# Sixteen-head attention with folded, split score products rewritten as paired 64-row products of plain fp32

### Which function is being tuned?

```python
# per core: x (256, 128), ctx (512, 96); HEADS = 16, D_HEAD = 64, INNER = 1024, SCALE = 1 / 8
def _attention(x, ctx, wq, wk, wv, wo, bo):
    q = (x @ wq).reshape(B, S, HEADS, D_HEAD).transpose(0, 2, 1, 3)
    k = (ctx @ wk).reshape(B, T, HEADS, D_HEAD).transpose(0, 2, 1, 3)
    v = (ctx @ wv).reshape(B, T, HEADS, D_HEAD).transpose(0, 2, 1, 3)
    attn = jnp.einsum('bhid,bhjd->bhij', q, k) * SCALE
    attn = jax.nn.softmax(attn, axis=-1)
    out = jnp.einsum('bhij,bhjd->bhid', attn, v)
    return out.transpose(0, 2, 1, 3).reshape(B, S, INNER) @ wo + bo

n = _layer_norm(h, ln1_g, ln1_b)
h = h + _attention(n, n, wq1, wk1, wv1, wo1, bo1)                                   # "self0", 256 keys
h = h + _attention(_layer_norm(h, ln2_g, ln2_b), context, wq2, wk2, wv2, wo2, bo2)  # "cross0", 512 keys
```

### What does the change do?

The folded weights, the splits of t and x, and the split of the first values' weights are gone. Two neighbouring heads (a pair, 128 columns of a weight) have their queries and keys projected in plain fp32 into the one bank X, from where ScalarE copies them to the chip's memory; the queries' weights are scaled by 1/8 on GpSimd. The scores of the pair are plain fp32 products over 64 rows: one head's operands lie on partitions 0 to 63, the other's on 64 to 127, and the program alternates the two. Four banks of scores (the three and the chain's bank Y) serve two pairs of units; the probabilities' ring grows from 3 to 4. The loop over units becomes a loop over steps of two units, and in cross0 a step is one block of queries for both heads. The chains' steps between the units are placed anew, the context and audio products move from Y to X, and the filler products before later steps become fp32 ones of 128 columns.

```diff
+        SCORE_BANKS = (SC[0], SC[1], SC[2], Y)
...
-            def fold(layer, half, i, bank):
-
-                width = (D, C)[layer]
-                rows = slice(E0 * i, E0 * i + E0)
-                for jj in range(4):
-                    last = nc.tensor.matmul(bank[:, jj * width:(jj + 1) * width], fold_q[layer][half][rows, jj, :],
-                                            fold_k[layer][half][rows, jj, 0:width], start=True, stop=True)
-                return last
...
+            def project_self(key, pair):
+
+                half, cols = pair // 4, slice(P * (pair % 4), P * (pair % 4) + P)
+                pe.wait_ge(sem["query_weights_scaled"], (1, 2, 2, 2, 3, 3, 3, 3)[pair])
+                pe.wait_ge(sem["wk1a_loaded" if half == 0 else "wk1b_loaded"], 16)
+                fill_bank(key)
+                nc.tensor.matmul(X[:, 0:S], first_weights["wq1"][half][:, cols], xz[:, 0:S], start=True, stop=True)
+                fills(nc.tensor.matmul(X[:, S:2 * S], first_weights["wk1"][half][:, cols], xz[:, 0:S], start=True, stop=True), key)
+
+            def project_keys(key, pair):
+
+                fill_bank(key)
+                fills(nc.tensor.matmul(X[:, :], part["wk2"][:, P * pair:P * (pair + 1)], ctx_t[:, :], start=True, stop=True), key)
+
+            def project_queries(key, pair):
+
+                fill_bank(key)
+                fills(nc.tensor.matmul(X[:, 0:S], part["wq2"][:, P * pair:P * (pair + 1)], xz[:, 0:S], start=True, stop=True), key)
...
-                if ph.name == "self0":
-                    last = three_products(X[0:D, 0:S], (m_hi[:, h, :], m_lo[:, h, :]), (x_hi[0][:, :], x_lo[0][:, :]))
-                else:
-                    last = nc.tensor.matmul(X[0:C, 0:S], m2[:, h, :], xz[:, 0:S], start=True, stop=True)
-                last.then_inc(sem["attention_t"], 1)
...
-            def scores(ph, u):
-                h, part, s = u // ph.per_head, u % ph.per_head, ph.s
-                n = ph.at("scores", u)
-                bank_free(SCORES_FREED, n - 3)
-
-                pe.wait_ge(sem["attention_t_lo"], ph.at("t_lo", h + 1))
-                bank = SC[n % 3]
-                right = (x_hi[s], x_lo[s]) if ph.name == "self0" else (ctx_hi[s][0:C, :], ctx_lo[s][0:C, :])
-                for k, qb in enumerate(range(QB) if ph.per_head == 1 else (part,)):
-                    out, q = bank[:, k * S:k * S + ph.keys], slice(qb * P, (qb + 1) * P)
-                    last = three_products(out, (t_hi[0:ph.t_rows, h % 2, q], t_lo[0:ph.t_rows, h % 2, q]),
-                                          (right[0][:, :], right[1][:, :]))
-                last.then_inc(sem["attention_scores"], 1)
...
+            def pair_scores(ph, step):
+
+                pair, blocks = (step, range(QB)) if ph.per_head == 1 else (step // 2, (step % 2,))
+                for of in "kq":
+                    key = projection_key(ph, pair, of)
+                    pe.wait_ge(sem[bank_read(key)], FILL[key])
...
+                if step >= 2:
+
+                    pe.wait_ge(sem["attention_exp"], ph.at("exp", 2 * step - 2))
+                queries, keys_of = pair_operands(ph, pair)
+                for n, qb in enumerate(blocks):
+                    for i in range(2):
+                        rows = slice(E0 * i, E0 * i + E0)
+                        last = nc.tensor.matmul(SCORE_BANKS[(2 * step + i) % 4][:, n * S:n * S + ph.keys],
+                                                queries[rows, qb * P:(qb + 1) * P], keys_of[rows, :], start=True, stop=True)
+                        if n == len(blocks) - 1:
+                            last.then_inc(sem["attention_scores"], 1)
...
+                for step in range(ph.steps):
+                    if step + 1 < ph.steps:
+                        pair_scores(ph, step + 1)
+                    for u in (2 * step, 2 * step + 1):
+                        turn_probs(ph, u)
+                    for content in ph.projections(step):
+                        project(ph, content)
+                    g = ph.ends_group(step)
                     if g is not None:
                         head_outputs(ph, g)
...
+            def projected_copy(key, readers):
+
+                act.wait_ge(sem[filled(key)], FILL[key])
+                act.wait_ge(sem["attention_scores"], readers)
+                copy(projected_tile(key), projected_bank(key)).then_inc(sem[bank_read(key)], 1)
...
+                for step in range(ph.steps):
+                    turned_copy(ph, 2 * step)
+                    if step + 1 < ph.steps:
+                        exps(ph, 2 * step + 2)
+                    for content in ph.projections(step):
+                        project(ph, content)
+                    if step + 1 < ph.steps:
+                        exps(ph, 2 * step + 3)
...
-            def t_low(ph, h):
-
-                dve.wait_ge(sem["attention_t_hi"], ph.at("t_hi", h + 1))
-                low_part(t_lo[0:ph.t_rows, h % 2, :], X[0:ph.t_rows, 0:S],
-                         t_hi[0:ph.t_rows, h % 2, :]).then_inc(sem["attention_t_lo"], 1)
...
+            def scale_queries(pack, cols):
+
+                pool.wait_ge(sem[f"{pack}_loaded"], 16)
+                tile = part[pack][:, cols]
+                signal(nc.gpsimd.tensor_scalar(tile, tile, E0 ** -0.5, None, ALU.mult), "query_weights_scaled")
```

More of the change, by code:

```diff
@@ L112, in freed, with head_of, projections, ends_group @@
         return [("attention_exp", self.at("exp", u + 1)) for u in range(self.units)], []
+    def head_of(self, u):
+        return (u, 0) if self.per_head == 1 else (2 * (u // 4) + u % 2, u // 2 % 2)
+    def projections(self, step):
+        if self.name == "self0":
+            return ("qk0", "v0", "qk1", "v2") if step is None else (f"qk{step + 2}",) if step + 2 < PAIRS else ()
+        if self.name == "cross0":
+            if step is None:
+                return "q0", "k1"
+            pair = (step + 1) // 2 + 1
+            return (f"{'qk'[step % 2]}{pair}",) if pair < PAIRS else ()
+        return ()
     def at(self, what, n):
         return self.before[what] + n
[L118 to L125, removed]
+    def ends_group(self, step):
+        return step // self.per_head - 1 if step % self.per_head == 0 and step else None
+MAKE = {"self0": lambda: Attention("self0", "turned", S),
+        "cross0": lambda: Attention("cross0", "turned", T),
         "self2": lambda: Attention("self2", "shifted", S),
@@ L133 @@
 STEPS = {
-    "start": "stats hat ln1 split v0 v2 f2 f3 ctx v1 v3 bo1",
-    "fold2": "f0 f1 f2 f3",
+    "start": "stats hat ln1 ctx v1 v3 bo1",
     "audio": "audio astats ahat audio_t",
[1 row of a table removed]
[1 row of a table added]
     "mid0": "wo stats hat ln2",
@@ L170 @@
          "mid2": {"stats": "m2"}, "mid3": {"stats": "m3"}}
-SPLITS = {"start": {"split": "ln1"}}
 def steps_of(name, first=None, last=None):
@@ L243 @@
 NORM = {}
-SPLIT = {}
 def bank_name(key):
     chain, s, content = key
+    if chain == "self0" and content[0] == "v":
+        return "third" if content == "v0" else "chain"
+    if chain in ("self0", "cross0", "audio") or chain == "start" and content != "ln1":
+        return "spare"
     if chain == "values2":
-        return "spare" if content in ("w0", "w2", "w4", "w6") else "aside"
+        return "spare" if content in ("w0", "w2", "w4", "w6", "k0") else "aside"
     if chain in ("keys2", "keys3"):
@@ L277, in enter, with fill @@
 def enter():
-    for table in (PLAN, SCORES_FREED, TURNED_FREED, PHASES, FILL, NORM, SPLIT):
+    for table in (PLAN, SCORES_FREED, TURNED_FREED, PHASES, FILL, NORM):
         table.clear()
-    fills = dict.fromkeys(("chain", "spare", "aside", "beside", "first", "second"), 0)
+    fills = dict.fromkeys(("chain", "spare", "aside", "beside", "first", "second", "third"), 0)
+    def fill(key):
+        fills[bank_name(key)] += 1
+        FILL[key] = fills[bank_name(key)]
     norms = {0: 0, 1: 0}
@@ L292, in enter @@
         PLAN.append(planned(pieces))
[L293 to L312, removed]
+        for content in PHASES[phase].projections(None) if phase else ():
+            fill((phase, 0, content))
+        at = 0
+        for step in range(PHASES[phase].steps if phase else ALONE_UNITS):
+            for content in PHASES[phase].projections(step) if phase else ():
+                fill((phase, 0, content))
+            while at < len(PLAN[-1]) and PLAN[-1][at][0] <= step:
+                chain, s, name = PLAN[-1][at][1]
+                at += 1
+                for content in (name,) * (name in FILLS[chain]) + MORE_FILLS.get((chain, name), ()):
+                    fill((chain, s, content))
+                if name in NORMS.get(chain, {}):
+                    norms[s] += 1
+                    NORM[chain, s, NORMS[chain][name]] = norms[s]
 IDLE_PRODUCTS = {
@@ L378, in program @@
         early_at, late_at = 0, 0
-        for name in ("fold1a", "wv1a", "fold1b", "wv1b"):
+        for name in EARLY_PACKS:
             rows, width, _ = PACKS[name]
```

(138 more changed lines are left out.)

252 lines of the change are left out of this document (91 added, 161 removed), and 4 rows, old and new, of tables (IDLE_PRODUCTS, STEPS).

### Where does the old version spend its time?

How to read it: one execution, slowest core, us unless ns; L and a number is a source line. 1 busy time by engine, 2 the same in 40 slices (tenths; PEclk the granted TensorE clock), 3 DMA queues, 4 the chain that set the end, 5 groups by cost and what they waited for, 6 DMA issues and landing times.

```text
span 306.6 us, 5669 instructions; the slowest of 8 cores (303.1 to 306.6 us)
## 1 busy us (share of the span) xinstructions
PE 272.9 (89%) x2056; PEld 199.1 (65%) x2056; DVE 178.5 (58%) x454; ACT 180.6 (59%) x440; POOL 32.9 (11%) x63
## 2 busy tenths in 40 slices
PE   5879987899899999998989889898987998879985
PEld 4768876767587777775877476564754555665653
DVE  2346887432576666665346676984784776263512
ACT  2365755551376666664362337797447878759582
POOL 3460019100300000000100020000000000000300
PEclk9799999799999999999999999799977999999999
DMA  6996000000000000000000000000000000000000
GB/s 156 276 350 205 8 1 0 2 0 0 3 0 1 2 0 2 1 1 2 0 2 0 0 2 1 0 2 3 0 0 2 0 2 3 0 0 3 2 0 19
DMA packets 2381, 8.08 MB, mean 26 GB/s; under 512 B 241, under 2 KB 1106, under 8 KB 2098
## 3 DMA queue, kind: packets, MB, share of 16 engines
q1 hardware_dynamic: 2354, 7.72, 8.5%
HBM read 7.59 MB, written 0.13 MB: 25 GB/s over the span
## 4 chain that ended last, share of the span: by engine, by line
PE 69%; ACT 12%; DVE 11%; issue 4%; DMA 2%; POOL 1%; SPq 0%; DVEq 0%; ACTq 0%; POOLq 0%
PE turned L555 7%; PE heads_out L1065 7%; PE turned L961 5%; PE scores L940 4%; PE scores L512 3%; PE scores L513 3%; PE chain_bank L645 3%; PE scores L514 3%; PE scores L572 3%; DVE nmax L1943 3%; PE heads_out L975 2%; PE queries_m L915 2%; ACT query_masks L1146 2%; PE chain_bank L550 2%; PE chain_bank L555 2%
## 5 line engine op out<-in xcount | busy, mean ns | idle before, releaser
L1943 DVE TENSOR_REDUCE nmax<-scores 128x1 f32<-128x512 f32 (+1 forms) x96 | 65.1, 685 | 20.9 <-PE scores L514 10.4
L1414 ACT ACTIVATE probs<-scores,nmax 128x256 f32<-128x256 f32 (+1 forms) x64 | 36.5, 575 | 3.0 <-DVE nmax L1943 3.0
L572 PE MATMUL scores<-wv_hi 128*128 128x512 f32 x116 | 32.6, 411 | 0.0
L555 PE MATMUL turned<-first,probs 128*128 128x128 f32 x192 | 29.5, 276 | 0.7 <-ACT probs L1414 0.5
L1434 ACT ACTIVATE probs_t<-turned 128x512 f32<-128x512 f32 x48 | 26.6, 596 | 4.2 <-PE turned L961 3.2
L555 PEld LDWEIGHTS turned<-first,probs 128*128 128x128 f32 x192 | 23.4, 142 | 5.7 <-ACT probs L1414 1.7
L1065 PE MATMUL heads_out<-probs_t,values 128*64 128x256 f32 x192 | 24.3, 387 | 1.9 <-issue 1.9
L572 PEld LDWEIGHTS scores<-wv_hi 128*128 128x128 f32 x116 | 20.5, 189 | 4.4 <-issue 0.7
L1146 ACT ACTIVATE t_hi<-queries_m 128x256 fp32r<-128x256 f32 (+1 forms) x32 | 12.2, 382 | 17.4 <-PE queries_m L514 9.1
L1146 ACT ACTIVATE query_masks<-scores 32x128 fp32r<-32x128 f32 x64 | 17.1, 267 | 7.2 <-PE scores L555 6.7
L2064 POOL TENSOR_TENSOR rstd<-var_eps,minus_half 128x2 f32<-128x2 f32 (+1 forms) x7 | 5.5, 792 | 145.9 <-DVE var_eps L1537 145.9
(11 more groups left out here) (300 smaller groups left out, 574.8 us busy)
## 6 DMA issues: line engine op xcount, KB each, us to landing
kept<-kept_dram SPq DMA_DIRECT2D x1, 1536.0 KB, 24.5
kept<-kept_dram SPq DMA_DIRECT2D x1, 1024.0 KB, 16.9
rows<-rows_dram SPq DMA_DIRECT2D x1, 960.0 KB, 12.9
keys<-fold_dram SPq DMA_DIRECT2D x1, 896.0 KB, 14.3
keys<-late_dram SPq DMA_DIRECT2D x1, 528.0 KB, 11.5
values<-fold1a_dram SPq DMA_DIRECT2D x1, 512.0 KB, 5.6
values<-fold1b_dram SPq DMA_DIRECT2D x1, 512.0 KB, 7.4
late<-late_dram SPq DMA_DIRECT2D x1, 384.0 KB, 17.3
```

The source lines that it names most:

```text
L555: return nc.tensor.transpose(out, in_, ident)
L572: nc.tensor.matmul(SC[2][:, :], split["wv1"][0][:, 0:128], split["wv1"][0][:, 512:1024], start=True, stop=True)
L1414: last = nc.scalar.activation(out, src, ACT.Exp, bias=nmax[:, h * QB + qb:h * QB + qb + 1], accum_out=sums[:, qb, h:h + 1])
L1943: nc.vector.tensor_reduce(nmax[:, at:at + width], src, AX.X, ALU.max, negate=True).then_inc(sem["attention_max"], 1)
```

### How fast was the old version?

| what | before |
|---|---|
| median of 3 runs (lowest to highest) | 310.74 us (309.03 to 312.32) |
| profiled execution, its own time | 308.46 us |
| its span on the slowest core | 306.6 us (all cores 303.1 to 306.6) |
| TensorE matmul (PE) busy | 272.9 us (89%) |
| VectorE (DVE) busy | 178.5 us (58%) |
| ScalarE (ACT) busy | 180.6 us (59%) |
| GpSimd (POOL) busy | 32.9 us (11%) |
| chain that ended last | PE 69%, ACT 12%, DVE 11%, issue 4%, DMA 2% |

### What was expected?

The prediction took TensorE as cross0's limit, with ScalarE close after the change, and self0 as less tightly filled. From 310.7 us it took 2 for cross0, 12.5 for self0 and 1 for the start: about 296 us, range 285 to 310.

### Faster or slower?

New time over old: 0.9535, so faster.

The changed kernel takes 295.75 us (294.55 to 296.89, 4 runs) against 310.72 us for the kernel before (4 runs); the ratio is 0.9535, with a 95% interval of 0.9465 to 0.9605. It is faster, by 15 us.

The account below looks back on a forecast made before the run.

Parts of the forecast that it names:

- Folds in self0: Self0: the change takes the folds out, some 6.5 us of TensorE with the 64-row products shown and the first values' split.
- Dropping the split of t from the wait between projection and scores: Self0: the split of t leaves this wait; part of the 12.5 us forecast there, with no size of its own.
- Self0 at 44 us, 12.5 less: Self0, 56.6 us before: about 5.3 us a pair with waits for bank X, plus 2 for extras, gives 44 us.
- The sum itself: Self0 after the change: ScalarE needs about 4.3 us a pair, mostly exponentials, and TensorE about 4.1.
- The start, put at 1 us: Start of the kernel: without folds ahead of the first scores it gives perhaps 1 us.
- Cross0, forecast to give 2 us: Cross0: 4 us less on TensorE over eight pairs, counted as 2 because ScalarE comes close to the limit.
- the sum of 7.2 us a pair: Cross0: a pair falls from about 7.7 to 7.2 us if 64-row halves overlap, with scores at about 1.9.
- the 0.5 us that the forecast counted as gain: Cross0: 0.5 us less per pair of heads on TensorE, 4 us over eight pairs.
- The strongest way to the other side: 64-row halves don't overlap, cross0 takes 8 us more, self0's serial loop gives back only 5: 314 us.
- The 8.7 us that was forecast for a pair: Cross0, in the strongest way to the other side: a pair's time if the 64-row halves don't overlap.

### Why was the prediction right in its time, and where its steps missed?

The main cause of the gain is that the folds of the weights are gone. With only the folds and their copies left out of the kernel before, and the split score products kept, it took 299.54 us against 310.07, a ratio of 0.9664; the whole change has 0.9535. So the folds account for about 3.4 of 4.65 percentage points, 10.5 of 15.0 us by the medians. With the low part of t left out as well, the output product after cross0 comes 134.2 us after the start, where the changed kernel has it at 134.0 and the kernel before at 147.2 (sums of the stages' medians). The forecast was 296 us and the measurement is 295.75, but this closeness is in part luck: the 12.5, 1 and 2 us that were forecast for self0, the start and cross0 came out as 10.7, 2.3 and 0.2, 13.2 instead of 15.5, and what is left lies within the spread of the runs.

- **Folds in self0, said to hold, with the first values' split, some 6.5 us of TensorE: right in mechanism, too small in size.** Leaving out the folds alone shortened self0 from 56.8 to 48.35 us, by 8.4. The chain of the kernel before shows each of the six folds as 1.06 to 1.37 us, 6.7 together, and where a score product follows, it is longer by 0.2 to 0.3 us (0.32 instead of 0.12). The forecast did not count the start of the products behind the folds. The first values' split was left out by no run of its own.

- **Dropping the split of t from the wait between projection and scores: this step failed for self0.** With the low part left out and the folds kept, self0 took 57.05 us against 56.8; with the folds gone as well, 48.2 against 48.35. The program has its scores two units ahead of the turns, and in self0 of the kernel before TensorE waited for the low part only twice, for 0.2 and 1.0 us. At the start the split is on the path: without folds, the chain to the first maximum has two low parts of 0.43 and 0.42 us on core 1, and the first maximum came at 10.5 us without both, against 12.15 without folds alone. With the folds kept it did not come sooner (14.7 against 14.45), but there the cores lie up to 3.8 us apart, with the same fp32r product at 0.12 us on some and 0.21 on others.

- **Self0 at 44 us, 12.5 less: it took 46.1, 10.7 less.** Of these, 8.4 are the folds. The other 2.2 lie between the kernel without folds and the changed one, and no run shows their cause. Projections and scores of two heads take 0.86 + 1.06 us in the chain, where t took 0.72 and the scores 1.42, which is 0.22 more; but the eight turns behind them take 1.02 instead of 0.88, so only 0.08 us a pair is left, 0.6 over eight pairs. It was right that TensorE would fill self0 less: it holds about 26 us of the chain there, from about 40, and ScalarE's exponentials wait 6.9 us for row maxima. The sum itself was off on both engines: it gave ScalarE 4.3 us a pair and TensorE 4.1, while ScalarE was busy for 27.4 us in self0, 3.4 a pair, and a pair's products, turns and head outputs hold TensorE for 4.3 (0.86 + 1.06 + 1.02 + 1.38) before any other chain's work.

- **The start, put at 1 us: it gave 2.3.** The first maximum came at a median of 12.2 us instead of 14.45. In the kernel before, the two folds ahead of the first scores held TensorE for 1.7 to 3.1 us, behind the load of their weights; with the folds alone left out it came at 12.15. That the changed kernel comes out the same is not shown to have this one cause, as it has projections there and, on its slowest core, waits for their weights.

- **Cross0, forecast to give 2 us: it gave 0.2.** A pair takes 7.71 us where it took 7.67. The step that failed is the sum of 7.2 us a pair: it priced the scores at the overlap seen in the head outputs, 1.9, and the turns as before, 1.76; they took 2.12 and 2.04. The overlap is real: with both heads' products put on the same 64 rows, a step's scores took 1.91 us instead of 1.06, cross0's stretch (from the output product after self0 to that after cross0) 89.1 us instead of 75.7, and the kernel 312.06 us in the one run that counts here, no faster than the kernel before. What the sum lacked is a price for passing between 64-row and 128-row products. With all products over 128 rows, in the same order, scores and turns took 2.59 us a step instead of 2.93, and the stretch 84.0 us instead of 89.1: without overlap, sixteen such passages there and back cost 5.1 us of cross0. Those 0.34 us a step, 0.68 a pair, are larger than the 0.5 us that the forecast counted as gain. The Trainium skill, on the page TensorEngine Tiling (Array Packing), section Key Properties, says that changing the tiling mode drains TensorE; the trace agrees, in that the loading of the first turn's weights begins 0.08 us before the scores end behind 64-row products, and 0.59 us before it behind 128-row ones.

- **The strongest way to the other side, halves that do not overlap, with 8 us more in cross0, only 5 given back in self0 and 314 us in all: it did not come about, and its total was about right by luck.** With both heads on the same 64 rows, so that nothing overlaps, the kernel took 312.06 us; a pair took 9.4 us (109.32 to 118.73 in the chain), cross0's stretch 13.2 us more than before, and self0 gave back 7.3. The 8.7 us that was forecast for a pair is what it took with all 128 rows, without the passages.

So the paired products alone are no gain in cross0: they replace t and three split products at the same time per pair, because 13.4 us of overlap pay for fp32's larger price and for the passages, some 5 us by the kernels without overlap. They pay in self0, and there mainly by making the folds unnecessary.

### What carries over to other kernels?

Price work that a rewrite makes unnecessary (here the folds, each on TensorE's chain) before the products that it makes cheaper: the folds were worth about 10 us, and a pair's products in cross0 came out no cheaper at all. When two 64-row products are set side by side among 128-row ones, count the passage there and back, 0.34 us here, against the overlap, 0.85 us here for 512 fp32 columns. By the same prices, an estimate that no run tests, a single pair of 256-column products (0.43 us each) between two passages would keep less than 0.1 us. Taking a wait out is worth nothing where the program runs far enough ahead of it, which leaving it out alone shows.

### What did the runs show of the hardware that was not expected?

- Passing from 128-row to 64-row products and back cost 0.34 us a step where the halves did not overlap: the scores took 1.91 us against 1.72 over 128 rows, and the eight turns behind them 1.02 against 0.87. With overlap the turns took 1.02 as well.
- Two 512-column fp32 products on different halves of the rows took 1.06 us, of which about 0.2 is the passage, so that the overlap itself is nearly whole: the second product adds 0.85 us when it is put on the same half. The page TensorEngine Tiling (Array Packing) of the Trainium skill, section Theoretical Speedup, gives up to twice for a dimension of at most 64; the trace agrees, at 1.91 against 1.06 with the passages in both.
- The folds, four 64-row products of 96 or 128 columns on one half of the rows, took 1.06 to 1.09 us at either width in five of the six. The first of a fold's eight records took 0.28 to 0.31 us and each other 0.11, and the score product behind it about 0.2 us more than elsewhere. That fits the same passage, about 0.2 us at either end, as part of the folds' price; no run isolates it there.
